# Row maxima of two heads transposed together, with zero rows in K for the other head

**Profile.** The page is one execution under the profiler, slowest core; times in us unless marked ns, Lnnn a source line. Parts: engine busy times, 40 slices in busy tenths (PEclk is TensorE's granted clock), DMA queues, the critical chain, the costliest instruction groups (busy, mean ns, idle before and its releaser), DMA issues.

```text
span 97.3 us, 1938 instructions; the slowest of 8 cores (95.8 to 97.3 us)
## 1 busy us (share of the span) xinstructions
PE 81.7 (84%) x690; PEld 53.8 (55%) x690; DVE 74.0 (76%) x139; ACT 62.6 (64%) x116; POOL 64.7 (66%) x105
## 2 busy tenths in 40 slices
PE   4967978999877969999999799998797899999300
PEld 1324636664435643367355654763596799999200
DVE  5494669999999894678898999646649588577570
ACT  0605678734996799459957969789416875466820
POOL 6999202995599579999966999967206653456600
PEclk9999999999999999999999999999999999999995
DMA  0768998913534999950000000000000000000033
GB/s 6 198 127 225 323 217 163 317 70 108 197 118 105 170 253 184 300 144 1 0 7 0 0 0 0 7 0 0 0 0 0 7 0 0 0 0 0 0 108 108
DMA packets 8724, 8.42 MB, mean 87 GB/s; under 512 B 2812, under 2 KB 7692, under 8 KB 8716
## 3 DMA queue, kind: packets, MB, share of 16 engines
q1 hardware_dynamic: 7884, 7.92, 31.5%
q10 hardware_dynamic: 832, 0.40, 1.8%
HBM read 6.30 MB, written 1.57 MB: 81 GB/s over the span
## 4 chain that ended last, share of the span: by engine, by line
PE 51%; DVE 23%; DMA 7%; ACT 6%; issue 4%; POOL 3%; SPq 2%; DVEq 0%; ACTq 0%; POOLq 0%
PE ps L1190 9%; DVE nmax L720 8%; PE ps L999 8%; PE ps L990 7%; DMA xT<-in_attn_xT 7%; PE ps L961 4%; PE ps L1127 3%; PE ps L1201 3%; PE ps L972 3%; PE ps L962 2%; DVE power L643 2%; PE ps L905 2%; DVE power L649 2%; PE ps L927 2%; PE ps L1007 2%
## 5 line engine op out<-in xcount | busy, mean ns | idle before, releaser
L720 DVE TENSOR_REDUCE nmax<-ps 128x2 f32<-128x1024 f32 (+3 forms) x24 | 24.3, 1040 | 3.8 <-PE ps L962 3.5
L515 ACT ACTIVATE probs<-ps 128x512 f32<-128x512 f32 x40 | 22.1, 591 | 7.1 <-PE ps L990 6.8
L419 POOL TENSOR_TENSOR f_l<-f_full,f_h 128x256 fp32r<-128x256 f32 x12 | 9.0, 754 | 11.1 <-ACT f_h L576 11.1
L990 PE MATMUL ps<-q_st,k_st 98*128 98x256 bf16 (+3 forms) x72 | 13.5, 284 | 2.2 <-ACT probs L515 1.3
L338 POOL TENSOR_SCALAR_AFFINE_SELECT probs<-probs 128x512 f32<-128x512 f32 x16 | 10.5, 675 | 1.9 <-ACT probs L515 1.7
L961 PE MATMUL ps<-k_st,q_st 98*128 98x384 bf16 (+2 forms) x48 | 10.2, 275 | 0.9 <-DVE nmax L720 0.6
L962 PE MATMUL ps<-k_st,q_st 124*128 124x128 bf16 x64 | 10.4, 220 | 0.2 <-DVE nmax L720 0.2
L372 POOL TENSOR_TENSOR lifted<-w_raw,power 128x384 f32<-128x384 f32 x6 | 5.9, 998 | 6.1 <-DVE power L649 6.1
L571 ACT ACTIVATE sgate<-ps,s_gate 128x256 f32<-128x256 f32 x12 | 5.7, 473 | 6.4 <-PE ps L1190 6.4
L990 PEld LDWEIGHTS ps<-q_st,k_st 98*128 98x128 bf16 x72 | 5.7, 97 | 6.7 <-ACT q_st L511 2.4
L838 DVE SCALAR_TENSOR_TENSOR f_full<-ps,s_up,sgate 128x256 f32<-128x256 f32 x12 | 5.7, 479 | 4.5 <-ACT sgate L571 4.4
(11 more groups left out here) (126 smaller groups left out, 204.5 us busy)
## 6 DMA issues: line engine op xcount, KB each, us to landing
w_raw<-in_ffn_gate_w SPq DMA_DIRECT2D x2, 384.0 KB, 5.9
w_raw<-in_ffn_up_w SPq DMA_DIRECT2D x2, 384.0 KB, 5.1
q_st<-q_scratch SPq DMA_DIRECT2D x4, 192.0 KB, 5.9
k_st<-k_scratch SPq DMA_DIRECT2D x4, 192.0 KB, 6.5
w_raw<-in_ffn_down_w SPq DMA_DIRECT2D x2, 384.0 KB, 9.7
xT<-in_attn_xT SPq DMA_DIRECT2D x2, 256.0 KB, 6.3
resid<-in_attn_x SPq DMA_DIRECT2D x1, 512.0 KB, 8.0
w_qk<-in_attn_Wq ACTq DMA_DIRECT2D x2, 128.0 KB, 5.5
```

Source lines behind the costliest of these rows:

```text
L419: pool.tensor_tensor(f_l[:, ic, cols], f_full[:, n % 3], f_h[:, ic, cols].bitcast(F32), ALU.subtract).then_inc(flo_ready, 1)
L515: act.activation(probs[:, w % 2, u, :], ps[:, u % 2, :], ACT.Exp, scale=SCALE).then_inc(exp_done, 1)
L720: dve.tensor_reduce(nmax[:, w % 2, i, heads[0]:heads[-1] + 1], src, AX.X, ALU.max, negate=True).then_inc(max_taken, 1)
L990: m = pe.matmul(ps[:, u % 2, c0:c0 + n], k_st[0:RP, w, h, P * j:P * j + P], q_st[0:RP, w, h, q0:q0 + n], start=True, stop=True)
```

**Timings so far.**

- time, median of 3: 99.3 us
- the profiled execution: time, span of its slowest core: 99.07 us, 97.3 us
- busy: TensorE, VectorE, GpSimd, ScalarE: 81.7, 74.0, 64.7, 62.6 us
- chain that ended last, by engine: TensorE 51%, VectorE 23%, DMA 7%, ScalarE 6%
- ScalarE copy of the maxima's rows (L511), 8 of them: 8.0 us busy, 1003 ns each

**Computes.**

```python
q = einsum('btc,hcd->bhtd', x, Wq) + bq;  k, v likewise
probs = softmax(q @ k.T * D ** -0.5 + causal)
x = layernorm(x + (probs @ v).reshape(T, C) @ Wo + bo)
fuse = silu(x @ fp8(gate_w) * gate_scale) * (x @ fp8(up_w) * up_scale)
out = layernorm(x + fuse @ fp8(down_w) * down_scale)
```

**Patch.** The 2 heads of a pair and the 2 parts of each maximum become the 4 columns of one 128x4 tile, so that a pair of heads takes 4 transposes in place of 8. The 4 rows land on partitions 96 to 99 of PSUM, and are copied to the queries of both heads alike. In K, the rows of the head itself hold ones and those of the other head zeros (`tail_k`, made from the identity matrix and the mask). The stack itself begins at partition 0 now, in place of 2, and has 96 rows in the blocks off the diagonal of `scores_max`. The tail rows of groups 2 and 3 are copied from those of groups 0 and 1 by two transfers, in place of three transfers from constant tiles and a memset.

```diff
-    RM, RP = 2, 2 + NP * D
+    RS, RM = NP * D, 4
+    RP = RS + RM
     MG = 5
     RA = RP + -(-P // MG)
-    R0 = RP // 32 * 32
     HW = 32
...
-        zero_rows = sb("zero_rows", [RM, T], BF16)
+        below, head_rows = sb("below", [P, 1]), sb("head_rows", [P, 2])
+        tail_k = sb("tail_k", [P, 2, P], BF16)
...
-        k_one = sb("k_one", [P, 1])
         q_st, k_st = sb("q_st", [P, G, HG, T], BF16), sb("k_st", [P, G, HG, T], BF16)
         v_st = sb("v_st", [P, TB, H, HW])
         nmax = sb("nmax", [P, 2, TB, HG])
-        mpart = sb("mpart", [P, TB, 2, HG], BF16)
+        mpart = sb("mpart", [P, TB, 2, 2, 2], BF16)
         probs = sb("probs", [P, 2, NU, T])
...
         def max_row_bank(n):
-            return ps[0:RM, MB if n else YB, :].bitcast(BF16)
+            return ps[RS:RP, MB if n else YB, :].bitcast(BF16)[:, 0:T]
...
-            sp.wait_ge(zeros_ready, 1)
-            sp.dma_start(q_st[0:RM, 2:G].rearrange("p g h t -> p (g h) t"),
-                         zero_rows[:, :].unsqueeze(1).to_broadcast([RM, 2 * HG, T])).then_inc(zeros_loaded, 16)
-            sp.wait_ge(pool_const, 7 + 2 * MG)
-            for stack, rows in ((q_st, mask_q), (k_st, mask_k)):
-                sp.dma_start(stack[RP:RA, 2:G].rearrange("p g h (b t) -> p (g h b) t", b=TB),
-                             rows[RP:RA, :].unsqueeze(1).to_broadcast([RA - RP, 2 * HG * TB, P])).then_inc(mask_loaded, 16)
+            for n, stack in enumerate((q_st, k_st)):
+                sp.wait_ge(mask_filled, 1 + 2 * n)
+                sp.dma_start(stack[RS:RA, 2:G], stack[RS:RA, 0:2]).then_inc(mask_loaded, 16)
...
-            pool.memset(k_st[0:RM, 2:G].rearrange("p g h t -> p (g h t)").bitcast(F32), ONES).then_inc(ones_ready_late, 1)
...
-                pool.tensor_copy(mpart[:, :, 0, heads], nmax[:, w % 2, :, heads]).then_inc(mhi_ready, 1)
+                pool.tensor_copy(mpart[:, :, v, 0], nmax[:, w % 2, :, heads]).then_inc(mhi_ready, 1)
                 pool.wait_ge(mhi_ready, n + 1)
-                pool.tensor_tensor(mpart[:, :, 1, heads], nmax[:, w % 2, :, heads], mpart[:, :, 0, heads], ALU.subtract).then_inc(mpart_ready, 1)
+                pool.tensor_tensor(mpart[:, :, v, 1], nmax[:, w % 2, :, heads], mpart[:, :, v, 0], ALU.subtract).then_inc(mpart_ready, 1)
...
                 s, g, h0, bank, full = EVACS[n]
-                if n == 0:
-                    act.wait_ge(one_ready, 2)
-                    act.wait_ge(mask_filled, 2)
                 act.wait_ge(select_full, full)
-                src, dst = ps[0:RP, bank:bank + 2, :], (q_st, k_st)[s][0:RP, g, h0:h0 + 2, :]
-                if s:
-                    act.activation(dst, src, ACT.Identity, bias=k_one[0:RP, 0:1]).then_inc(act_stacked, 1)
-                else:
-                    act.activation(dst, src, ACT.Copy).then_inc(act_stacked, 1)
+                act.activation((q_st, k_st)[s][0:RS, g, h0:h0 + 2, :], ps[0:RS, bank:bank + 2, :], ACT.Copy).then_inc(act_stacked, 1)
 
...
             def empty_rows(w, v):
 
                 act.wait_ge(rows_full, 2 * w + v + 1)
-                act.activation(q_st[0:RM, w, 2 * v:2 * v + 2, :].rearrange("a h t -> a (h t)"), max_row_bank(2 * w + v), ACT.Copy).then_inc(rows_out, 1)
+                if w + v == 0:
+                    act.wait_ge(mask_loaded, 32)
+                act.activation(q_st[RS:RP, w, 2 * v:2 * v + 2, :], max_row_bank(2 * w + v).unsqueeze(1).to_broadcast([RM, 2, T]), ACT.Copy).then_inc(rows_out, 1)
...
-            dve.memset(zero_rows[:], 0.0).then_inc(zeros_ready, 1)
-            dve.memset(k_one[:], 0.0).then_inc(one_ready, 1)
             dve.memset(eps[:], EPS).then_inc(eps_ready, 1)
             dve.memset(sel, 0.0).then_inc(sel_zero, 1)
-            dve.wait_ge(one_ready, 1)
-            dve.memset(k_one[0:RM, :], 1.0).then_inc(one_ready, 1)
-
-            def fill_mask(stack, rows, g):
-
-                return dve.tensor_copy(stack[R0:RA, g:g + 2].rearrange("p g h (b t) -> p (g h b) t", b=TB),
-                                       rows[R0:RA, :].unsqueeze(1).to_broadcast([RA - R0, 2 * HG * TB, P]))
+
+            def fill_tail_k(h):
+
+                out = k_st[RS:RA, 0:2].rearrange("p g (e h) (b t) -> p (g e) h b t", h=2, b=TB)[:, :, h]
+                dve.tensor_copy(out, tail_k[RS:RA, h].unsqueeze(1).unsqueeze(1).to_broadcast(list(out.shape))).then_inc(mask_filled, 1)
...
+            dve.tensor_reduce(below[:], ident_bf[:, RP:P], AX.X, ALU.max).then_inc(flags_ready, 1)
+            dve.tensor_reduce(head_rows[:], ident_bf[:, RS:RP].rearrange("p (a h) -> p h a", h=2), AX.X, ALU.max).then_inc(flags_ready, 1)
             dve.wait_ge(pool_const, 5 + 2 * MG)
-            fill_mask(q_st, mask_q, 0).then_inc(mask_filled, 1)
+            dve.tensor_copy(q_st[RS:RA, 0:2].rearrange("p g h (b t) -> p (g h b) t", b=TB),
+                            mask_q[RS:RA, :].unsqueeze(1).to_broadcast([RA - RS, 2 * HG * TB, P])).then_inc(mask_filled, 1)
...
-            fill_mask(k_st, mask_k, 0).then_inc(mask_filled, 1)
+            dve.wait_ge(flags_ready, 2)
+            for h in range(2):
+                dve.tensor_scalar(tail_k[RS:RA, h, :], mask_k[RS:RA, :], below[RS:RA, 0:1], head_rows[RS:RA, h:h + 1],
+                                  ALU.mult, ALU.add).then_inc(tail_ready, 1)
+            dve.wait_ge(tail_ready, 2)
+            for h in range(2):
+                fill_tail_k(h)
...
-            dve.wait_ge(one_ready, 2)
-            dve.wait_ge(mask_filled, 2)
             dve.wait_ge(select_full, 3)
-            dve.tensor_scalar(k_st[0:RP, 0, 0:2, :], ps[0:RP, K01_BANK:K01_BANK + 2, :], k_one[0:RP, 0:1], None,
-                              ALU.add).then_inc(dve_stacked, 1)
+            dve.tensor_copy(k_st[0:RS, 0, 0:2, :], ps[0:RS, K01_BANK:K01_BANK + 2, :]).then_inc(dve_stacked, 1)
...
-                    m = pe.matmul(ps[0:RP, bank + h - heads[0], :], sel[rows, s, p, g, :], part[rows, s, p, :], start=p == 0, stop=p == NR - 1)
+                    m = pe.matmul(ps[0:RS, bank + h - heads[0], :], sel[rows, s, p, g, :], part[rows, s, p, :], start=p == 0, stop=p == NR - 1)
...
                 if u == 0 and w == 0:
+                    pe.wait_ge(mask_filled, 3)
                     pe.wait_ge(act_stacked, 1)
...
-                        pe.matmul(ps[:, bank, c0:c0 + P * i], q_st[0:RP, w, h, q], k_st[0:RP, w, h, 0:P * i], start=True, stop=True)
+                        pe.matmul(ps[:, bank, c0:c0 + P * i], q_st[0:RS, w, h, q], k_st[0:RS, w, h, 0:P * i], start=True, stop=True)
                     m = pe.matmul(ps[:, bank, c0 + P * i:c0 + P * i + P], q_st[0:RA, w, h, q], k_st[0:RA, w, h, q], start=True, stop=True)
...
-                for h in range(2):
-                    for i in range(TB):
-                        m = pe.transpose(max_row_bank(2 * w + v)[:, T * h + P * i:T * h + P * i + P], mpart[:, i, :, 2 * v + h], ident_bf[:])
+                for i in range(TB):
+                    m = pe.transpose(max_row_bank(2 * w + v)[:, P * i:P * i + P], mpart[:, i, v].rearrange("p a h -> p (a h)"), ident_bf[:])
```

More of the change, by code:

```diff
@@ L103, in layer @@
         sgate, f_full = sb("sgate", [P, 3, HT]), sb("f_full", [P, 3, HT])
-        sel = sgate[:].rearrange("p a n -> p (a n)").bitcast(BF16)[:, 0:4 * NR * RP].rearrange("p (s a e r) -> p s a e r", s=2, a=NR, e=2)
+        sel = sgate[:].rearrange("p a n -> p (a n)").bitcast(BF16)[:, 0:4 * NR * RS].rearrange("p (s a e r) -> p s a e r", s=2, a=NR, e=2)
         fold = f_full[:, 0, :].bitcast(BF16)[:, 0:32]
@@ L136, in layer @@
         w_in = [sem(f"w_in{piece}") for piece in range(NQ)]
-        warm_ready, pool_const, zeros_ready = sem("warm_ready"), sem("pool_const"), sem("zeros_ready")
-        zeros_loaded, v_pad = sem("zeros_loaded"), sem("v_pad")
-        one_ready, sel_zero, fold_ready, sel_ready = sem("one_ready"), sem("sel_zero"), sem("fold_ready"), sem("sel_ready")
+        warm_ready, pool_const, v_pad = sem("warm_ready"), sem("pool_const"), sem("v_pad")
+        sel_zero, fold_ready, sel_ready = sem("sel_zero"), sem("fold_ready"), sem("sel_ready")
+        flags_ready, tail_ready = sem("flags_ready"), sem("tail_ready")
         select_full, act_stacked, dve_stacked = sem("select_full"), sem("act_stacked"), sem("dve_stacked")
-        ones_ready_late, mask_filled = sem("ones_ready_late"), sem("mask_filled")
+        mask_filled = sem("mask_filled")
         mask_loaded = sem("mask_loaded")
@@ L178, in wait @@
                 eng.wait_ge(s, value)
-        ONES = 1.0019378662109375
         HALF = (slice(0, HT), slice(HT, T))
@@ L219, in load_run @@
                 eng.wait_ge(part_stored[k][p], 16)
-            r0, a0 = RM + NR * D * run, 1 - run if k % 2 else run
+            r0, a0 = NR * D * run, 1 - run if k % 2 else run
             rows = parts_of(k)[a0:a0 + NR, :, HG * (g % 2):HG * (g % 2) + HG, :].rearrange("a d h t -> (a d) h t")
@@ L628, in _ @@
             for s, p, slots in SLOTS:
```

(13 more changed lines are left out.)

**Forecast.** The prediction took TensorE to bound the kernel from about 31 to 63 us. From 99.3 us it took 1.1 for transposes and 0.2 for transfers, then put back 0.1 for nearly full VectorE and GpSimd: 98.1 us, between 97.2 and 99.1.

**After the run.** Change in run time: +2.9%.

The kernel takes 101.93 us, median of 3 runs (101.68 to 102.83), against 99.3 us: slower, ratio 1.0289 [1.0189, 1.0388]. The forecast was faster, 98.1 us.

A forecast was written before the change was run, and what follows sets the result against it.

The forecast's parts named there:

- halving the transposes takes 0.22 us off each of five groups on the chain, 1.1 us: Attention, about 31 to 63 us: four 128x4 transposes replace eight 128x2 per pair of heads, saving 5 x 0.22 = 1.1 us.
- the three groups off the chain: Attention: the three other groups of transposes lie where VectorE sets the pace, and give nothing.
- ScalarE's copy of 4x1024 takes as long as 2x1024, and starts earlier: Row-maxima copy ahead of scores: same elements per partition, so still about 1.0 us, starting about 0.2 us earlier.
- VectorE's additional fills fit into 0.88 us of idle time: Before the attention: additions of some 0.5 us should fit the idle time between 7.44 and 8.32 us.
- The strongest slower way named: New fills overrun 0.88 us, delay first remainders, cost about 1 us beyond transposes' gain; near 99.9 us; slower 0.09.
- Whole-row transfers free the queue, 0.2 us: Mask transfers: two whole-row transfers replace the repeated ones, freeing the queue for the weights behind them; given 0.2 us.

**Why the prediction was wrong.**

The main cause of the slower time that the runs show is that TensorE's clock falls to its lower level in the middle of the attention on some of the cores, and the slowest core is the time. TensorE's wait for ScalarE's exponentials before the scores of the second group of heads grew from 0.79 to 1.25 us. On 4 of 8 cores of the profiled run the clock then dropped near 37 us and stayed down to about 41 us; on one of them eight products with V took 1.92 us in place of 1.07. Those cores needed 86.6 to 87.1 us from the first selection matmul to the end, against 85.0 to 85.2 us on cores that were not disturbed.

All profiles together bear this out. Of the cores that had no wait for a load there, 10 of 24 fell behind the wait of 1.25 us, none of 29 behind waits of 0.79 to 1.02 us, and none of 18 where five matmuls on constant data filled the wait. (Another wait can do it too: two cores whose wait was filled fell behind 1.11 and 2.55 us of waiting for a load.) With the mask rows of the last two groups transferred in small pieces, as the kernel before does, no core of the profile was late or waited for a load: six cores fell and ended at 98.0 to 98.9 us, two kept their clock and ended at 96.6 and 96.9 us. The median core of all runs took 96.9 us before, 98.1 after, 97.2 after with the wait filled, 98.05 with pieces, 97.05 with pieces and the wait filled.

How much of the measured 2.9% the fall accounts for is less certain, as the slowest core is a maximum: where one disturbance goes, the next one sets the time. The kernel with pieces, in whose profile the fall stands alone, took 1.0176 of the time before, so 1.8% is the most that the runs give it. Filling the wait took the ratio from 1.0289 to 1.019, and with pieces from 1.0176 to 1.0116, that is 1.0 and 0.6 points, both with overlapping intervals. What is left then is, as far as the profiles show it, cores that were late for other reasons.

The Trainium skill, page "TensorE: Matmul & The Clock Gate", section "What's actually happening", says that the clock is gated between 1.2 and 2.4 GHz by how busy the engine has been recently. The trace agrees: filled with work, the wait no longer cost the clock (granted clock 1.00 in place of about 0.5).

Point by point:

- "The kernel is bound by TensorE, and halving the transposes takes 0.22 us off each of five groups on the chain, 1.1 us": the 0.22 us was right (0.61 to 0.39 us per group), the sum was not. With each transpose made twice, undisturbed cores were about 0.5 us longer, so that is what all of them are worth. The chain moved to ScalarE at once (6% to 15% of it), and the saving became waiting time: the wait was 0.23 us shorter with the transposes made twice. And of the three groups off the chain one, near 53.4 us, stands not beside VectorE but beside ScalarE, which carries the chain from 53.2 to 55.7 us.
- "ScalarE's copy of 4x1024 takes as long as 2x1024, and starts earlier": this is the step that failed first. The copy itself took as long (1017 against 1003 ns on the mean), but the forecast read its duration and not the distance between starts. A copy that begins at partition 96 doesn't overlap the exponentials around it, and exponential plus copy take 1.64 us in place of 1.38, measured in turn. The forecast gave this term nothing, though such a copy lay on the chain already: between 30 and 64 us the chain passed through one before and through four after. With 0.20 us more on ScalarE behind each copy of the kernel before, undisturbed cores were about 0.4 us longer, which is nearly all of the 0.5 us gained. The Trainium skill, page "ScalarE: Activation LUTs", section "What ACT_TABLE_LOAD costs", says that an ACTIVATE takes one element per cycle and lane whatever the function. The copy's own time agrees with that in so far as 2, 4, 32 and 128 rows of 1024 elements all took 1.00 to 1.05 us; the distance between starts shows that it isn't the whole price.
- Missing altogether: that a wait has a price beyond its length. 0.23 us of the wait's growth came with the fewer transposes and 0.20 us with the slower copies; either alone (waits of 1.02 and 0.99 us) showed one fall in 16 cores, on a core that also waited for a load. Both together showed four in 8, of which one core also waited for a load, and six in 8 in the kernel with pieces, where none did.
- "VectorE's additional fills fit into 0.88 us of idle time": right; 0.90 us were left. The strongest slower way named, an overrun there that ends near 99.9 us, did not happen; nor does the 99.9 us come out of its terms, as a loss of 1 us over 99.3 would end at 100.3. The direction it warned of came by another road.
- "Whole-row transfers free the queue, 0.2 us": the queue did come free, as the weight loads went out at 10.2 us in place of about 14.5, but the 0.2 us weren't found: the kernel before with these transfers alone took 1.0006 [0.997, 1.0042] of its time.

What stays open is the part that isn't the fall. In the profiles of the six kernels that have the change with its whole-row transfers, 17 of 48 cores waited for a load of the key stack, 0.17 to 2.55 us; in those of the five others, the kernel before with these transfers alone among them, none of 40. So it seems to be the transfers with something else of the change (with the pieces the weight loads behind them also go out later, at about 17 us), and what that is isn't shown. Their time of issue hardly differs: the transfer of the K rows went out at 8.7 us, and with the transfers alone at 7.9 to 9.0 us. Earlier weight loads by themselves don't do it: they went out as early with the transfers alone, and holding them back in the kernel after left the ratio at 1.0282. And even with the pieces and the wait filled, the kernel took 1.0116 [1.0008, 1.0223]: in its profile the slowest core was one that got x late and lost its clock near 10 us. Such cores occur in the kernel before too. With the wait filled 7 of 64 cores still had a low mean clock, with and without pieces, against 10 of 272 before; whether the change makes them more frequent, and how, isn't shown. The stack rows put back to partition 2 weren't tried.

**What to carry to other kernels.**

When a change makes the engine that sets the pace do less, look for the wait that will take the place of that work, and on TensorE ask what the wait does to the clock; a few matmuls on constant data in it are a cheap test (here none of the 18 cores fell whose wait was filled and that had no other wait there). Take the cost of an instruction from the distance between starts in the sequence where it stands, not from its own duration, above all when its partitions change. On eight cores compare the median core as well as the slowest: the median core here lost 1.2 us (96.9 to 98.1), and got all but 0.15 us of it back with pieces and the wait filled.

**What was not expected of the hardware.**

- An ACTIVATE that begins at partition 64 or 96 doesn't overlap its neighbours that begin at 0: 1.64 us per pair in place of 1.38, for 4 and 32 rows alike, while 2, 4 and 128 rows from partition 0 all took 1.38 to 1.40 us.
- The clock fell after a wait of 1.25 us on some cores and not on others with the same wait at the same time: 6 of 8 in one profile, none of the 7 that had no long wait for a load in another. In the first of these it cost 1.3 to 1.8 us from the first selection matmul to the end (86.6 to 87.1 us against 85.2).
